# Counting sort of the edges in a graph layer: ranks by chunk from joint four-bit histograms, and twelve late blocks instead of eight

## The diff under test

One histogram per pass is now made from comparisons with sixteen values: for each tile, `upto_high` and `upto_low` (4 bits each), whose products TensorE sums over eight tiles at a time into a joint cumulative count. Both passes' histograms are made at steps 5 and 13, from the unsorted `src`. One-hot rows are made for one chunk at a time, in three buffers, and the running counts take a chunk twice: once with `before_h` for itself, and once with `upto_h` when it has passed. The chunks are 2.75 steps apart (before 2.5) and the passes begin at steps 8 and 54 (before 4 and 53). The sorted rows are read back in two pieces. `keep_pace`, which held the scatters back, is gone. There are 12 late blocks, at steps 10, 17, ..., 87; their normalised rows stay in SBUF, and the first 4 are run between the first stage and the edge stage. The loads of the first two edge groups are issued ahead of the last four row stores. There are 6 buffers of normalised rows (before 4). Before step 6 ScalarE normalises all four tiles of a block, in the passes three of four in every second block (before two of four, and all four in the steps in which one-hot rows were made).

```diff
-    ND = 8
+    ND = 12
     NA = NB - ND
+    LATE_AT = tuple(10 + 7 * d for d in range(ND))
+    FILL = 4
+    XN = 6
-    OH = 49
+    PIECES = ((0, 2), (2, 14))
+    HEX = 16
...
-            passes = (Pass(0, 0, 2, 4, 5, by_low, LOW), Pass(1, 49, 51, 53, 54, by_src, HIGH))
+            passes = (Pass(0, 8, 5, 5, by_low, LOW), Pass(1, 54, 13, 14, by_src, HIGH))
...
+                self.starts = [first + 11 * c // 4 for c in range(CHUNKS)]
...
+            def by_scalar(q):
+                k = step_of(q)
+                if k < 6:
+                    return TB
+                return 3 if q % 2 and any(ps.starts[0] - 1 <= k <= ps.starts[-1] + 2 for ps in passes) else TB // 2
...
+                    if k == NB:
+                        for s in s_scat:
+                            sp.wait_ge(s, 2 * 16 * CHUNKS)
...
+                            for g in (0, 1):
+                                load_group(sp, by_src, er, rb, nxt, g, g, TB, T, rows_in[g])
+                    if k >= NB:
+                        store(NA + k - NB - 4)
...
                 def scatter(ps, c):
                     pool.wait_ge(s_rank, ps.n * CHUNKS + c + 1)
                     for j in range(CH):
                         t = c * CH + j
-                        keep_pace(ps, t)
...
-                nc.gpsimd.dma_start(pay[:, :, :], by_low.rearrange("(p t) w -> p t w", t=T)).then_inc(s_back, 16)
-                pool.wait_ge(s_back, 16)
+                for i, (lo, hi) in enumerate(PIECES):
+                    rows = by_low[lo * CH * P:hi * CH * P, :].rearrange("(c p j) w -> p c j w", p=P, j=CH)
+                    nc.gpsimd.dma_start(pay[:, lo * CH:hi * CH, :].rearrange("p (c j) w -> p c j w", j=CH), rows).then_inc(s_back[i], 16)
...
+                def compare(ps):
+                    for table, digits, last in ((upto_high, (high_f if n else digit_f)[:, :], column[:, HEX - 1:LOW:HEX]),
+                                                (upto_low, low_f[:, n, :], column[:, 0:HEX])):
+                        nc.vector.tensor_tensor(table[:, :].rearrange("p (t a) -> p t a", a=HEX),
+                                                digits.unsqueeze(2).to_broadcast([P, T, HEX]),
+                                                last.unsqueeze(1).to_broadcast([P, T, HEX]), ALU.is_le).then_inc(s_tab, 1)
...
+                def onehots(ps, c, between):
+                    g = ps.n * CHUNKS + c
+                    if g >= 3:
+                        dve.wait_ge(s_run, g - 1)
+                    for j in range(CH):
+                        last = nc.vector.tensor_scalar(onehot[:, g % 3, j, 0:ps.width], digits_h[:, 0:ps.width],
+                                                       digit_f[:, c * CH + j:c * CH + j + 1], None, ALU.is_equal)
...
+                def joint_counts(ps):
+                    each = P // HEX
+                    for t in range(0, T, each):
+                        w = min(each, T - t) * HEX
+                        last = nc.tensor.matmul(BANK_COUNT[0:w, 0:w], upto_high[:, t * HEX:t * HEX + w], upto_low[:, t * HEX:t * HEX + w],
+                                                start=t == 0, **start)
...
                 def running(ps, c):
+                    if c == 0:
+                        for i in range(2):
+                            nc.tensor.matmul(BANK_RUN[:, 0:ps.width], ones_f[:, :], grid[:, ps.n, i, 0:ps.width], start=i == 0, **start)
+                    else:
+                        for j in range(CH):
+                            nc.tensor.matmul(BANK_RUN[:, 0:ps.width], upto_h[:, :], onehot[:, (g - 1) % 3, j, 0:ps.width], start=False, **start)
+                    for j in range(CH):
+                        last = nc.tensor.matmul(BANK_RUN[:, 0:ps.width], before_h[:, :], onehot[:, g % 3, j, 0:ps.width], start=False, **start)
...
+        late_silus(0, FILL)
         node_made(act)
...
+        late_blocks(0, FILL)
         node_made(pe)
         node_drained(pe)
+        pe.wait_ge(late_s3, FILL)
         rows_T(0)
...
-        late_blocks(0, HALF)
+        late_blocks(FILL, HALF)
         border_totals()
         late_blocks(HALF, ND)
```

More of the change, by code:

```diff
@@ L104, in gnn_kernel @@
     FULL_P = E // T
-    assert T <= 256 and T % OH == 0
+    assert T <= 256 and PIECES[-1][1] == CHUNKS
     REST = E - FULL_P * T
@@ L250, in gnn_kernel, with __init__, picks_at, onehots_at @@
         class Pass:
[L253 to L265, removed]
-                return None
+            def __init__(self, n, first, joint, bases, dram, width):
+                self.n, self.joint, self.bases, self.dram, self.width = n, joint, bases, dram, width
+                self.starts = [first + 11 * c // 4 for c in range(CHUNKS)]
+            def picks_at(self, k):
+                for c, s in enumerate(self.starts):
+                    three = c + 1 == CHUNKS or self.starts[c + 1] - s == 3
+                    parts = ((), (0, 1, 2, 3), (4, 5, 6)) if three else ((0, 1, 2), (3, 4, 5, 6))
+                    if 0 <= k - s < len(parts) and parts[k - s]:
+                        return c, parts[k - s]
+                return None
+            def onehots_at(self, k):
+                if k == self.starts[0] - 1:
+                    return 0
+                return self.starts.index(k) + 1 if k in self.starts[:-1] else None
         def at(b):
@@ L283, in first_stage @@
             stored = [sem(f"n_stored{i}") for i in range(4)]
-            h_stored = [sem(f"h_stored{i}") for i in range(4)]
+            h_stored = [sem(f"h_stored{i}") for i in range(XN)]
+            late_h = sem("late_h_stored")
             st_done, ln_done, xc_done, nrm_v, nrm_a = (sem("n_" + s) for s in (
@@ L288, in first_stage, with late_before, nows, rows_at @@
                 "xT_done", "s1_done", "a_done", "s2_done", "b_done", "s3_done", "o_done", "row_done"))
-            s_w, s_w2, s_cst, s_staged, s_src, s_edges, s_pay, s_init, s_back, s_dve = (sem(s) for s in (
+            s_w, s_w2, s_cst, s_staged, s_src, s_edges, s_pay, s_init, s_dve = (sem(s) for s in (
                 "weights_in", "edge_weights_in", "constants_made", "stages_cleared", "src_in", "edges_in",
[L291 to L294, removed]
-            s_scat = [sem(f"scattered{i}") for i in range(CH)]
-            s_digit, s_key = sem("digit_steps"), sem("keys_as_integers")
-            s_scan = sem("scan_steps")
+                "payload_made", "tables_initialised", "constants_derived"))
+            s_back = [sem(f"sorted_by_low_in{i}") for i in range(len(PIECES))]
+            s_key, s_split, s_tab, s_hist, s_grid, s_base = (sem(s) for s in (
+                "digit_steps", "digits_split", "comparisons_made", "joint_counts_done", "base_steps", "bases_made"))
+            s_corr, s_fix, s_oh, s_run, s_pick, s_rank = (sem(s) for s in (
+                "correction_steps", "corrections_made", "onehots_made", "running_counts", "ranks_picked", "rank_indices_made"))
+            s_scat = [sem(f"scattered{i}") for i in range(CH)]
+            def late_before(q):
+                return sum(p < q for p in LATE_AT)
+            def nows(q):
+                return q - late_before(q)
+            def rows_at(q):
+                return at(NA + late_before(q) if q in LATE_AT else nows(q))
+            def normed(q):
+                return late[:, late_before(q), :, :] if q in LATE_AT else xn[:, nows(q) % XN, :, :]
+            def place_free(eng, q):
+                a = nows(q)
+                if q not in LATE_AT and a >= XN:
+                    eng.wait_ge(xT_done, a - XN + 1)
+                    eng.wait_ge(h_stored[a % XN], 16 * (a // XN))
+            def step_of(q):
+                return q - 1 if q < 9 else q - 2
             def batch_of(b):
@@ L414, in sync @@
                                      zeros[0:(hi - lo) // TB, :].rearrange("p (t f) -> p t f", t=TB)).then_inc(s_init, 16)
-                    if 0 <= k - 4 < NA:
-                        store(k - 4)
+                    if k == NB:
+                        for s in s_scat:
+                            sp.wait_ge(s, 2 * 16 * CHUNKS)
+                        sp.wait_ge(s_init, 16 * (-(-SPARE // TB) + len(groups) + ND))
+                        with nc.allow_non_contiguous_dma(reason="one word of each row"):
+                            for g in (0, 1):
+                                load_group(sp, by_src, er, rb, nxt, g, g, TB, T, rows_in[g])
+                    if k >= NB:
+                        store(NA + k - NB - 4)
+                    elif k not in LATE_AT and nows(k) >= 4:
+                        store(nows(k) - 4)
                     if NX <= k + NX - 2 < NB:
                         load_x(k + NX - 2)
[L419 to L424, removed]
-            def gpsimd(pool):
[L427 to L434, removed]
+            def gpsimd(pool):
                 def scatter(ps, c):
@@ L481, in gpsimd @@
                     pool.wait_ge(s, 2 * 16 * CHUNKS)
-                for b in range(NB - 4, NB):
```

(134 more changed lines are left out.)

379 lines of the change are left out of this document (184 added, 195 removed).

## What the kernel has to compute

```python
h  = relu(layernorm(x))                              # 50,000 x 128
xx = resmlp(0, h)
xs, xp, xd = (resmlp(i, h)[dst] for i in (1, 2, 3))
s = xx + segment_sum((attr32 @ w_rs) * xs, src)
p = segment_sum(((attr32 @ w_rp)[:, None, :] * attr3[:, :, None]) * xp[:, None, :], src)
d = segment_sum(((attr32 @ w_rd)[:, None, :] * attr5[:, :, None]) * xd[:, None, :], src)
pa, pb = split(p @ w_pp);  da, db = split(d @ w_pd)
out = x + resmlp(4, s + (pa * pb).sum(-2) + (da * db).sum(-2))
```

## Where the time went without the edit

| What | Before |
|---|---|
| Time, median of three runs | 1185.47 us |
| The profiled execution: its own time, its span | 1185.3 us, 1183.5 us |
| TensorE busy | 1106.1 us, 93% of the span |
| VectorE, ScalarE, GpSimd busy | 637.9, 754.9, 463.5 us |
| Share of the chain that ended last: PE, DVE, DMA, POOL | 85%, 9%, 2%, 2% |
| PE busy in 0 to 60 us, DVE busy there | 29.54 us, 53.85 us |
| PE busy in 60 to 120 us, DVE busy there | 59.23 us, 59.10 us |
| PE busy in 360 to 380 us | 3.55 us |

### Its profile

The page is one execution under the profiler, slowest core; times in us unless marked ns, Lnnn a source line. Parts: engine busy times, 40 slices in busy tenths (PEclk is TensorE's granted clock), DMA queues, the critical chain, the costliest instruction groups (busy, mean ns, idle before and its releaser), DMA issues.

```text
span 1183.5 us, 22905 instructions
## 1 busy us (share of the span) xinstructions
PE 1106.1 (93%) x6787; PEld 751.2 (63%) x6787; DVE 637.9 (54%) x2306; ACT 754.9 (64%) x1417; POOL 463.5 (39%) x423
## 2 busy tenths in 40 slices
PE   1899999699993899999999999999889999999998
PEld 0566766577772466666676666667446666666665
DVE  9899884987762456556556565565312222222222
ACT  2398999399994565565655655655466666666654
POOL 3067774067776346556556555554300000000000
PEclk8899999899997899999999999999999999999999
DMA  9289788378855033433333333324248888888874
GB/s 262 74 277 340 253 257 284 141 246 255 258 185 159 25 65 60 72 69 65 54 60 44 56 57 48 56 45 86 53 144 250 252 268 255 261 255 258 260 248 151
DMA packets 163870, 192.56 MB, mean 163 GB/s; under 512 B 58082, under 2 KB 82570, under 8 KB 163519
## 3 DMA queue, kind: packets, MB, share of 16 engines
q1 hardware_dynamic: 125742, 146.40, 41.5%
q0 software_dynamic: 23920, 19.29, 10.4%
q10 hardware_dynamic: 14112, 25.70, 5.7%
HBM read 95.11 MB, written 96.20 MB: 162 GB/s over the span
## 4 chain that ended last, share of the span: by engine, by line
PE 85%; DVE 9%; DMA 2%; POOL 2%; issue 1%; ACT 1%; SPq 0%; POOLq 0%; DVEq 0%; ACTq 0%
PE bank L1007 7%; PE quad L995 7%; PE bank L1561 6%; PE quad L999 5%; PE bank L1571 5%; PE bank L822 5%; PE quad L806 5%; PE bank L1635 4%; PE bank L1603 4%; PE quad L815 4%; PE bank L1636 4%; DVE onehot L599 3%; PE quad L984 3%; PE bank L1674 2%; DVE stat L494 2%; PE quad L1644 2%
## 5 line engine op out<-in xcount | busy, mean ns | idle before, releaser
L1217 POOL DMA_INDIRECT node_sums<-rowout,row_i x98 | 155.0, 1581 | 188.0 <-ACT rowout L1479 165.4
L924 DVE TENSOR_TENSOR rowout<-bank,xin 128x512 f32<-128x512 f32 x98 | 67.8, 692 | 252.3 <-PE bank L1007 252.3
L1007 PEld LDWEIGHTS bank<-wo_sb,s 128*128 128x128 f32 x784 | 102.8, 191 | 47.8 <-issue 47.8
L1250 DVE SCALAR_TENSOR_TENSOR h<-bank,b_sb,hT 128x512 f32<-128x512 f32 (+1 forms) x75 | 55.5, 740 | 139.2 <-PE bank L1571 139.2
L441 POOL DMA_INDIRECT edges_by_src<-pay,rank_i x98 | 99.8, 1018 | 74.6 <-DVE rank_i L630 45.0
L441 POOL DMA_INDIRECT edges_by_low<-pay,rank_i x98 | 99.9, 1019 | 67.5 <-DVE rank_i L630 38.2
L822 PEld LDWEIGHTS bank<-wo_sb,s 128*128 128x128 f32 x720 | 94.4, 191 | 43.7 <-issue 42.8
L720 ACT ACTIVATE xn<-xin,nbias,rnorm 128x128 f32<-128x128 f32 x210 | 100.7, 491 | 17.7 <-DVE nbias L545 17.7
L72 POOL DMA_INDIRECT yin<-node_h,er x98 | 94.9, 968 | 34.8 <-issue 29.6
L1007 PE MATMUL bank<-wo_sb,s 128*128 128x128 f32 x784 | 103.5, 275 | 0.9 <-DVE rowout L924 0.9
L995 PE MATMUL quad<-s,w_sb 128*128 128x512 f32 x196 | 100.5, 594 | 0.7 <-ACT s L945 0.4
(11 more groups left out here) (206 smaller groups left out, 2317.5 us busy)
## 6 DMA issues: line engine op xcount, KB each, us to landing
xin<-in_x_dram SPq DMA_DIRECT2D x196, 256.0 KB, 3.6
node_h<-xn SPq DMA_DIRECT2D x98, 256.0 KB
yin<-node_sums SPq DMA_DIRECT2D x98, 256.0 KB, 3.9
out_dram<-rowout ACTq DMA_DIRECT2D x98, 256.0 KB, 3.7
node_sums<-rowout SPq DMA_DIRECT2D x90, 256.0 KB
border_sums_by_tile<-border_sums SPq DMA_DIRECT2D x24, 256.0 KB, 2.0
pay<-edges_by_low POOLq DMA_DIRECT2D x1, 2058.0 KB, 10.7
node_sums<-zeros SPq DMA_DIRECT2D x8, 256.0 KB
```

The lines of the kernel that those rows point to most:

```text
L1007: last = nc.tensor.matmul(BANK_O[:, j * P:(j + 1) * P], s3[:, s, j * P:(j + 1) * P], wo_sb[:, m, :], start=True, stop=True)
L1217: nc.gpsimd.indirect_dma_start(out=ysum, out_offset=bass.IndirectOffsetOnAxis(ap=row_i[:, t % 2, j:j + 1], axis=0), in_=urow[:, t % 2, j, ...
```

## Timing with the edit

New time over old: 0.9955, so close to no change.

The changed kernel takes 1179.87 us (median of 8 runs, 1178.41 to 1181.15) against 1185.46 us for the kernel before on the same chip: a ratio of 0.9955, 95% interval 0.9944 to 0.9966, so 5.6 us faster. Its profiled execution took 1181.09 us, with a span of 1179.2 us.

The account below looks back on a forecast made before the run. TensorE was taken as the bound except at the beginning and the seam; the edge stage begins 19 us earlier, less 3.6 us in the final stage, leaving 15 to 18 us: 1168 us predicted, range 1151 to 1183 us.

Parts of the forecast that it names:

- the first stage ends some 20 us earlier: First stage: its end was to come some 20 us earlier, with the edge stage beginning near 365 us instead of 384.
- TensorE bounds the time, except at the beginning and at the seam: Where the change acts: TensorE sets the time, except for waits of 23.3 us at the start and 19.4 us before the edge stage.
- strongest way to the other side: Both sorting passes: VectorE sets the pace with 43 us of one-hot rows, ending near 1192 us; chance of slower 0.09.
- Four blocks of 3.05 us are 12.2 us: First stage: four more late blocks take 12.2 us of TensorE work out, at 3.05 us each.
- The blocks fill the old wait at the seam: Before the edge stage: four blocks, 2.16 us each plus activations about 10 us in all, mostly inside the old 19.4 us wait.
- The running counts' second taking: Sorting passes: taking every chunk twice adds 21 us of TensorE work, counted as nil against the counting matmuls that go.
- The beginning gives 8 to 10 us: Kernel's beginning: 8 to 10 us gained of 23.3 us waiting for one-hot rows, which VectorE still makes later.
- Pass two begins about 20 us earlier, and so does the end of the sort: Second sorting pass: bases ready beforehand, beginning about 20 us earlier; first gather lands about when the four blocks are through.

## Afterwards

### Why the prediction was wrong

The forecast was a gain of 17 us, with the edge stage beginning near 365 us; the gain was 5.6 us, and the edge stage began at 376.8 us. The direction was right, the sum was not, and the step that failed is "the first stage ends some 20 us earlier". The forecast added up what TensorE would save there, 12.2 us of blocks and 8 to 10 us of waiting. The stage ended 0.9 us earlier, at 363.4 us for 364.3 us.

**The main cause: pass two, and with it the end of the first stage, hangs on pass one's scatters, and what TensorE saved in pass one did not bring these forward.** The forecast had no term for GpSimd, whose 98 scatters in pass one already ran back to back in the kernel before, 128.5 us from the first start to the last. After the change they took 139.1 us: VectorE, which now made the one-hot rows among its picks and statistics, and early in pass one the comparisons for pass two (2.85 and 1.70 us), was busy 138.1 of 148 us between 57 and 205 us (124.6 us before). GpSimd waited 9.0 us for its ranks ahead of the second, third and fourth of fourteen chunks; up to there, from 57 to 100 us, the chain that ended last lies almost wholly on VectorE. From 100.85 us on the scatters ran back to back again. The last started at 201.1 us, 8.1 us later than before. TensorE meanwhile idled 12.4 us of the 148 us (0.8 us before), and its granted clock averaged 0.94 there (1.00 before).

The variants agree. With 10.1 us of TensorE's products taken out of pass one, the edge stage began only 1.8 us earlier: the early waits of GpSimd stayed, and the chain that ended last lay on its scatters from 101 to 194 us. With 17.8 us of statistics taken off VectorE there, the edge stage began 8.9 us earlier, and the kernel took 1172.65 us; the fourth chunk's scatters came 6.2 us earlier, and behind them the chain lay on the scatters again.

What lay behind that date grew. In the changed kernel and in four variants with the same blocks and the same pass two, the first stage ended 136.9 to 138.1 us after pass two's first scatter, although that scatter moved between 217.6 and 231.4 us; in each of them TensorE had then finished 46 blocks and had 40 to go. Before the change it was 121.6 us, with 38 or 39 blocks to go. Seven of the twelve late steps lie ahead of pass two, so the blocks that they took out came from a stretch where this won nothing.

Point by point:

- *TensorE bounds the time, except at the beginning and at the seam.* This held for the kernel before, where TensorE was busy 147.2 of the 148 us from 57 to 205 us. But it was not the only limit there: the scatters ran back to back beside it. And it was carried over to the kernel after, where VectorE had taken on the one-hot rows. The forecast named VectorE's pace as its strongest way to the other side, for both passes and with 1192 us. By the waits of GpSimd it came only up to the fourth chunk of pass one.
- *Four blocks of 3.05 us are 12.2 us.* The block's price was right. With eight late blocks instead of twelve the first stage ended 9.0 us later. In the changed kernel the four were run between the stages, where they and the handover took 13.4 us (10 us forecast), and added 3.4 us to the final stage (3.6 us forecast).
- *The blocks fill the old wait at the seam.* The wait was 19.4 us because the sort ended late. The new sort ended 19.1 us earlier while the first stage did not, so the wait was gone before it could be filled: with eight late blocks the edge stage began 2.8 us after the first stage. Twelve cost some 3.6 us more than eight by the medians.
- *The running counts' second taking (each chunk's one-hot rows go through TensorE twice) is offset by the counting that goes.* As work, nearly: by the summed busy time of its lines the counting took 25.8 us of TensorE and the second takings 24.6 us, though all the sort's products together rose from 49.9 to 55.6 us. By place, no: the counting lay where TensorE waited for VectorE anyway, and the 13 second takings of 0.59 us in pass two, 7.7 us, lie where TensorE binds. A third taking of eleven chunks there, 6.5 us of work, moved the edge stage by 4.4 us and the median by 7.1 us.
- *The beginning gives 8 to 10 us.* By 57 us TensorE had been busy 8.6 us more. The gain was real and was spent in pass one. Of the 23.3 us of waiting that it was taken from, 9.4 us lay at the beginning of pass two.
- *Pass two begins about 20 us earlier, and so does the end of the sort.* It was 17.1 and 19.1 us. This is where the measured gain comes from: read-back to first pick no longer holds 98 one-hot rows and their counting, and the last scatter of pass one is followed by the first of pass two after 24.5 us instead of 49.7 us.

What stays open is how much faster scatters would be worth: no run made them cheaper. The three engines were close to balance in pass one. Products *added* to TensorE there cost 6.1 us when they stood ahead of those that the picks wait for, and 3.5 us behind them, for 8.6 us of work; with them ahead, GpSimd waited 8.6 us for ranks after 101 us, and 0.5 us without them. So more work on TensorE delayed the scatters, while less on it did not bring them forward.

### What to carry to other kernels

When work leaves the limiting engine, add up what the other engines have in the same stretch before taking the gain: here VectorE was already at 59 of 60 us early in pass one, and the one-hot rows were moved into that stretch, and GpSimd's scatters ran back to back through all of pass one. Look for such an engine even where its busy time looks low: there GpSimd was busy 98.9 of 128.5 us by the profile, with a gap of about 0.3 us between two scatters in every run. Where a stage has a fixed meeting point in the middle (here the read-back between two sorting passes), forecast the date of that point first and then the rest of the stage from it; savings ahead of it count only if they move its date. A filler for a wait must be checked against the same change's other parts: one of them may already have removed the wait.

### What the runs showed of the hardware

Cutting the columns of a `bn_stats` to a quarter took only a third off its time: 284 ns for 128 columns, 185 ns for 32. By these two points that is 1.03 ns for each column taken away and some 150 ns that stay. The Trainium skill says on the page "VectorE: DVE Perf Modes", under "The DRAIN you can't avoid", that the next operation of VectorE doesn't start until the pipeline has emptied; whether the 150 ns have to do with it, no run here shows.

A scatter of 128 rows of 168 bytes kept GpSimd busy for 0.97 us (median), and the next one started 1.27 us after its start. In the kernel before, 98 of them took 128.5 us from the first start to the last, 1.32 us each.

The same bytes read back in two pieces landed later than in one: the second piece, 1764 of the 2058 KB, took 12.95 us where the single transfer had taken 10.70 us, although the first piece, two chunks of fourteen, let VectorE take its digits at 210.8 us. The order of the rows in the read-back differs as well, and the DMA engines were busier with everything together (a share of 0.96 during the second piece, 0.91 during the single transfer); no run parted these.
